# Graph network with two edge convolutions: the edge sums in two float32r parts instead of three bfloat16 ones

### Which function is being tuned?

```
def edgeconv(x, src, dst, wa, ba, g, be, rm, rv, wb, bb):
    x_i, x_j = x[dst], x[src]
    m = concatenate([x_i, x_j - x_i], axis=-1)
    m = relu(m @ wa.T + ba)
    m = (m - rm) * (g * rsqrt(rv + BN_EPS)) + be
    m = m @ wb.T + bb
    return segment_sum(m, dst, num_segments=N)

h = relu(edgeconv(x, ...layer 1...))
h = h / maximum(norm(h, axis=-1), 1e-12)
return layernorm(x + edgeconv(h, ...layer 2...))
```

### What was edited?

The messages are kept in two float32r parts, and the one-hot matrices are float32r. ScalarE writes the first part, VectorE subtracts it from the message and writes the second; a cast, a second subtraction and the tile `msg_rest` go. `edge_sums` runs two passes for each tile instead of three.

```diff
-        msg_part = sb("msg_part", [128, 2, 3, HALVES * C], BF16)
-        msg_rest = sb("msg_rest", [128, 2, HALVES * C])
-        onehot = sb("onehot", [128, 2, HALVES, SUB], BF16)
+        msg_part = sb("msg_part", [128, 2, 2, HALVES * C], F32R)
+        onehot = sb("onehot", [128, 2, HALVES, SUB], F32R)
...
                     for t in range(TILES):
-                        for k in range(3):
+                        for k in range(2):
                             last = nc.tensor.matmul(ps_z[0:PN, s, t * C:(t + 1) * C],
                                                     onehot[:, slot, s, t * PN:(t + 1) * PN],
                                                     msg_part[:, slot, k, s * C:(s + 1) * C],
-                                                    start=False, stop=(t == TILES - 1 and k == 2))
+                                                    start=False, stop=(t == TILES - 1 and k == 1))
...
-                    V.tensor_tensor(msg_rest[:, slot, :], ps_e[:, 2 * C:4 * C], msg_part[:, slot, 0, :],
-                                    ALU.subtract).then_inc(L["mrest_made"], 1)
+                    V.tensor_tensor(msg_part[:, slot, 1, :], ps_e[:, 2 * C:4 * C], msg_part[:, slot, 0, :].bitcast(F32),
+                                    ALU.subtract).then_inc(L["mout_made"], 1)
                     mark(0)
-                    dve.wait_ge(L["mrest_made"], i + 1)
-                    V.tensor_copy(msg_part[:, slot, 1, :], msg_rest[:, slot, :]).then_inc(L["mmid_made"], 1)
                     mark(1)
-                    dve.wait_ge(L["mmid_made"], i + 1)
-                    V.tensor_tensor(msg_part[:, slot, 2, :], msg_rest[:, slot, :], msg_part[:, slot, 1, :],
-                                    ALU.subtract).then_inc(L["mout_made"], 1)
```

More of the change, by code:

```diff
@@ L246, in layer @@
                     "xl_made", "loc_made", "onehot_made", "mout_made",
-                    "mrest_made", "mmid_made", "stats_made", "sums_min",
+                    "stats_made", "sums_min",
                     "root_inverted",
```

### Where does the old version spend its time?

One profiled execution on the slowest core, in us unless ns is written; L12 is line 12 of the kernel. 1 busy time (PEld: TensorE's weight loads), 2 busy tenths in 40 slices (PEclk: granted clock), 3 DMA queues, 4 the chain that ended last, 5 costly groups with the idle time before them and its releaser, 6 DMA issues.

```text
span 1658.5 us, 47074 instructions
## 1 busy us (share of the span) xinstructions
PE 1592.4 (96%) x14502; PEld 1509.4 (91%) x14502; DVE 1491.9 (90%) x6577; ACT 1229.0 (74%) x2888; POOL 1023.1 (62%) x1074
## 2 busy tenths in 40 slices
PE   2899999999999999999979999999999999999995
PEld 2799999999999999999969999999999999999995
DVE  7699989999899998999849999999999999999996
ACT  1566666666666666666638888888888888888886
POOL 3676666666666666666546666666666666666661
PEclk9899999999999999999979999999999999999998
DMA  2565555555555555555537777777777777777774
GB/s 54 178 200 171 177 170 174 179 177 176 169 176 176 176 168 177 177 177 177 162 123 231 244 238 241 242 241 240 242 243 240 241 240 241 241 243 239 242 240 137
DMA packets 215909, 330.93 MB, mean 200 GB/s; under 512 B 30031, under 2 KB 198225, under 8 KB 215848
## 3 DMA queue, kind: packets, MB, share of 16 engines
q1 hardware_dynamic: 181671, 259.50, 47.5%
q0 software_dynamic: 34176, 70.80, 16.5%
HBM read 227.17 MB, written 103.02 MB: 199 GB/s over the span
## 4 chain that ended last, share of the span: by engine, by line
PE 92%; POOL 2%; DVE 2%; DMA 2%; issue 1%; ACT 1%; SPq 0%; DVEq 0%; POOLq 0%
PE ps_z L603 20%; PE ps_u L577 16%; PE ps_z L613 15%; PE ps_x L558 10%; PE ps_e L566 8%; PE ps_e L588 7%; PE ps_g L550 7%; PE ps_e L567 7%; PE ps_e L585 2%; POOL gathered L462 2%; DMA gathered<-in_x_dram,edge_idx 1%; DVE packed L913 0%; DVE found L908 0%; ACT y_out L769 0%; DMA win_src_i<-in_src_dram,win_idx 0%
## 5 line engine op out<-in xcount | busy, mean ns | idle before, releaser
L462 POOL DMA_INDIRECT gathered<-in_x_dram,edge_idx x524 | 512.9, 979 | 288.9 <-PE ps_g L550 134.4
L462 POOL DMA_INDIRECT gathered<-h_dram,edge_idx x524 | 496.6, 948 | 305.5 <-PE ps_g L550 149.3
L603 PE MATMUL ps_z<-wp,act_t 128*128 128x128 f32 x3144 | 438.1, 276 | 0.8 <-DVE wp L1039 0.6
L603 PEld LDWEIGHTS ps_z<-wp,act_t 128*128 128x128 f32 x3144 | 393.8, 192 | 1.8 <-ACT act_t L747 1.0
L577 PE MATMUL ps_u<-x_part,wl_part 128*128 128x384 f32 x1572 | 368.9, 370 | 2.6 <-ACT x_part L729 1.8
L613 PE MATMUL ps_z<-msg_part,onehot 128*128 128x128 bf16 x4716 | 349.7, 219 | 2.2 <-DVE msg_part L1085 2.1
L769 ACT ACTIVATE y_out<-y_sum,shift,rinv 128x128 f32<-128x128 f32 x786 | 343.8, 493 | 0.9 <-DVE shift L1144 0.9
L613 PEld LDWEIGHTS ps_z<-msg_part,onehot 128*128 128x128 bf16 x4716 | 308.4, 98 | 9.7 <-DVE onehot L1073 3.1
L577 PEld LDWEIGHTS ps_u<-x_part,wl_part 128*128 128x128 f32 x1572 | 283.3, 190 | 17.3 <-ACT x_part L729 2.1
L1065 DVE TENSOR_TENSOR x_part<-ps_x,x_part 128x384 fp32r<-128x384 f32 x524 | 264.6, 547 | 3.1 <-ACT x_part L729 3.1
L747 ACT ACTIVATE act_t<-ps_u,cols 128x768 f32<-128x768 f32 x262 | 235.1, 897 | 15.7 <-PE ps_u L577 15.7
(11 more groups left out here) (127 smaller groups left out, 2076.6 us busy)
## 6 DMA issues: line engine op xcount, KB each, us to landing
x_in<-in_x_dram SPq DMA_DIRECT2D x131, 384.0 KB
h_dram<-y_out SPq DMA_DIRECT2D x131, 384.0 KB, 2.5
x_in<-h_dram SPq DMA_DIRECT2D x131, 384.0 KB, 4.7
res_in<-in_x_dram SPq DMA_DIRECT2D x131, 384.0 KB
out_dram<-y_out SPq DMA_DIRECT2D x131, 384.0 KB, 3.1
gathered<-in_x_dram,edge_idx POOLq DMA_INDIRECT x524
gathered<-h_dram,edge_idx POOLq DMA_INDIRECT x524
all_src_i<-in_src_dram SPq DMA_DIRECT2D x1, 488.3 KB
```

The source lines that it names most:

```text
L462: nc.gpsimd.indirect_dma_start(out=gathered[:, slot, k, :], out_offset=None, in_=IN[L.n], in_offset=bass.IndirectOffsetOnAxis(ap=edge_idx[ ...
L603: nc.tensor.matmul(ps_z[0:PN, s, t * C:(t + 1) * C], act_t[:, slot, at:at + PN], wp[:, n, :], start=(t == 0), stop=False)
```

### How fast was the old version?

| what | value |
|---|---|
| time, median of 3 runs | 1661.52 us (1659.96 to 1662.34) |
| the profiled execution's own time | 1660.4 us |
| its span | 1658.5 us |
| TensorE matmul busy | 1592.4 us (96%), 14502 instructions |
| TensorE weight load busy | 1509.4 us (91%) |
| VectorE busy | 1491.9 us (90%) |
| ScalarE busy | 1229.0 us (74%) |
| chain that ended last | PE 92%, of it line 603 20%, line 577 16%, line 613 15% |

### What was expected?

The prediction took TensorE to bound the kernel: 1661.5 us plus 87 us (0.33 us more a step for one-hot passes, 262 times) gave 1748 us, range 1720 to 1790.

### Faster or slower?

Run time went up by 3.8%.

The changed kernel took 1723.08 us, median of 4 runs (1721.5 to 1726.24), beside 1660.74 us for the kernel before: a ratio of 1.038, 95% interval 1.0367 to 1.0393, or 62 us more. The direction and the kind of cause were forecast, but the forecast rise was 87 us.

What follows compares the result with a forecast made beforehand.

Steps and rivals of the forecast that it cites:

- TensorE bounds the step and every pass is paid in full: TensorE, busy 96% of the span, makes 92% of the chain; one-hot products' cost counts in full, 262 times.
- The load and not the columns sets the pace of a narrow float32r pass, at 111 ns: One-hot passes over 128 columns: weight load cannot hide, so 111 ns each, where columns alone would give about 58 ns.
- the two worse cases that were named: One-hot passes: load and columns add up, or each runs like a float32 product, 222 ns; 2097 us, about one in ten.
- the case for faster: One-hot weight load hides after all, passes at about 60 ns: saves 73 us, ends at 1588 us; chance 0.14.
- The bfloat16 group costs 9 x 56 ns = 0.50 us, so the change adds 1.33 - 1.00 = 0.33 us a step, 87 us in all: One-hot products: two nine-pass groups a step, 1.00 us, become twelve passes at 111 ns, 1.33 us; 262 steps add 87 us.
- VectorE's savings do not come back as time: VectorE loses a cast and a 411 ns subtraction but has slack on the chain, so no time is gained.

### Why the forecast had the direction right and the size too large

**The cause of the slowdown.** The change made the weight load of every one-hot pass too long to hide behind 128 columns. The times fit one reading: a pass on TensorE starts when the columns of the pass ahead are through and its own weights are loaded, and the load begins about when the pass ahead starts (in the bfloat16 and float32 groups its record begins 2 ns behind that start). A bfloat16 load is hidden behind 128 columns, so such passes follow at 56 ns. A float32r load takes as long as a float32 one: its record went from 98 to 193 ns, and the passes follow at 112 ns. Twelve passes at 112 ns cost more than eighteen at 56. Shown by taking each side away: with 192 moving columns instead of 128 the time stayed at 1722.4 us, with 64 weight columns instead of 128 it fell from 1723.1 to 1596.2 us, and with 256 columns behind each load and half as many loads it fell to 1579.9 us. The number of passes alone would have paid: bfloat16 with two parts instead of three took 1577.0 us.

One count fits the first half of a step in all eight kernels. It runs from the start of the six float32 node passes to the second weights of the next edge product, with 112 ns for a pass behind a float32 or float32r load, 56 ns for a bfloat16 one, 61 ns for a float32r one with 64 weight columns (a fitted value; the records start 60 ns apart), 118 ns for a float32r one over 256 columns (as the records start) and 216 ns for a float32 pass over 256 columns:

| kernel | counted, us | read in the timeline, us |
|---|---|---|
| before: 6 x 112 + 8 x 56 + 112 + 2 x 216 | 1.66 | 1.66 |
| changed: 6 x 112 + 6 x 112 + 2 x 216 | 1.78 | 1.77 |
| bfloat16, two parts: 6 x 112 + 5 x 56 + 112 + 2 x 216 | 1.50 | 1.49 |
| float32r, 192 columns: as changed | 1.78 | 1.77 |
| float32r, 64 weight columns: 6 x 112 + 5 x 61 + 112 + 2 x 216 | 1.52 | 1.51 |
| float32r, 256 columns: 6 x 112 + 3 x 118 + 2 x 216 | 1.46 | 1.47 |
| float32r between the products: as changed | 1.78 | 1.77 |
| bfloat16 between the products: 6 x 112 + 3 x (2 x 56 + 112) + 2 x 216 | 1.78 | 1.77 |

Where a group of shorter passes ends with 112, that is its last pass, which is charged with the load of the float32 pass behind it.

The second half of a step, where the group is followed by the turn of the next step's gathered edges (four float32 transposes) and not by a product, has another sum. From the start of the node passes to the turn of the nodes, the kernel before and then the changed one:

```profile
1145.69 0.83 PE L603 MATMUL ps_z<-wp,act_t 128*128 128x128 f32 x6
1146.36 0.67 PE L613 MATMUL ps_z<-msg_part,onehot 128*128 128x128 bf16 x9
1146.86 0.61 PE L550 MATMUL ps_g<-ident,gathered 128*128 128x128 f32 x4
1147.30 0.82 PE L558 MATMUL ps_x<-ident,x_in 128*128 128x128 f32 x6
```

```profile
1147.18 0.83 PE L602 MATMUL ps_z<-wp,act_t 128*128 128x128 f32 x6
1147.77 0.87 PE L612 MATMUL ps_z<-msg_part,onehot 128*128 128x128 f32 x6
1148.47 0.62 PE L549 MATMUL ps_g<-ident,gathered 128*128 128x128 f32 x4
1148.93 0.82 PE L557 MATMUL ps_x<-ident,x_in 128*128 128x128 f32 x6
```

This half went from 1.61 to 1.75 us. As medians over all steps, it grew by 138 ns and the first half by 114 ns.

Point by point:

- *TensorE bounds the step and every pass is paid in full*: right. Six bfloat16 passes less a step gave 83 us, 53 ns each.
- *The load and not the columns sets the pace of a narrow float32r pass, at 111 ns*: right, but the number came in part by luck. It was taken from float32 passes over 128 columns, as if their loads alone held them up. Those passes cannot tell the load from the columns: two float32 passes over 256 columns take 0.43 us of the chain, 0.84 ns per column, so 128 float32 columns take 108 ns by themselves. That the float32r load takes 112 ns was shown only afterwards, by the wider and narrower passes. It is 112 ns, and the runs told above rule out the two worse cases that were named (load and columns added up, a narrow pass run like a whole float32 product). They rule out the case for faster too, a load that hides. The Trainium skill ("TensorE: Matmul & The Clock Gate", "LDWEIGHTS (loading the stationary operand)") gives a load as its weight columns divided by 1.2, in ns, whatever the number of rows. As an estimate from it, that is 107 ns for 128 and 53 ns for 64. The passes at 112 and 61 ns lie near it, 5 and 8 ns above. The Trainium skill (the same page, "Weight-path perf modes — Fast Weight Load (FWL) and DoubleRow") has a fast load for 128 weight columns of types other than float32. That the bfloat16 passes follow at 56 ns agrees, and by these traces float32r does not get it.
- *The bfloat16 group costs 9 x 56 ns = 0.50 us, so the change adds 1.33 - 1.00 = 0.33 us a step, 87 us in all*: this is the term that was mis-sized. The 0.50 us came from the chain, and the chain ends the group where its last pass lets go. In the first half of a step, the float32 product behind it still needs its own 112 ns load, and the last bfloat16 pass has only 53 ns of columns to hide it: 56 ns more, which the chain books on the group that follows. There the old group costs 8 x 56 + 112 = 560 ns and the new one 6 x 112 = 672 ns, 112 ns more and not 168. With the bfloat16 passes put in three short runs between float32 products instead of one long one, the same passes took 54 us more, 51 ns for each further exit from a short run. In the second half, leaving the bfloat16 group costs only 6 ns (the second transpose starts 115 ns behind the first, where 109 is the pace), so the old group costs 9 x 56 + 6 = 510 ns. The new one takes about 645 ns (a median of 1753 ns for this half, less 6 x 112 for the node passes and 4 x 109 for the transposes), its last pass being shorter than 112.
- *Both halves together* cost 114 + 138 = 252 ns more a step and not 2 x 168 = 336, and 262 x 252 ns = 66 us. Of the 22 us by which that is below 88, some 15 us are the hidden 56 ns of the first half (262 x 56 ns), the rest lies in the second half. The spans of the two profiled executions, 1658.5 and 1724.4 us, differ by just that; the medians of the times differ by 62 us, the profiled execution of the changed kernel being its slowest.
- *VectorE's savings do not come back as time*: right. Its busy time fell from 1491.9 to 1438.5 us, and its idle time ahead of the subtraction, waiting for ScalarE's first part, grew from 99.5 to 149.6 us.

That leaving a group costs time because of the next load, and not because the type changes, fits two more rows. The float32r passes with 64 weight columns start 60 ns apart, but the six take 410 ns ahead of a float32 product (a median stretch of 1514 ns, less 6 x 112 and 2 x 216), 50 ns more than 6 x 60. And the transposes, which cost only 6 ns to enter from bfloat16, have short load records, 141 ns where those of the products have 192. As an estimate from these rows, a load holds up the next pass by its record less some 80 ns: 192 - 80 = 112, 136 - 80 = 56 (60 was measured), 141 - 80 = 61 (56 + 6 = 62 was measured). By it the last float32r pass ahead of the transposes should take some 61 ns; it took about 85, and why is open.

### What carries over to other kernels?

Count a narrow pass by the longer of its columns and its weight load, and count the load of the pass behind a group as part of that group, by what that pass is: 56 ns ahead of a product here, 6 ns ahead of a transpose. Before reading a pace as the price of a load, check that the columns alone do not account for it. A wider type that saves passes pays only where the moving part is wide enough to cover its load: here float32r passes over 128 columns cost the same as over 192, so splitting into more bfloat16 parts (eighteen passes) beat fewer float32r ones (twelve). Where a group of short loads sits between long ones, keep it in one run: cut into three, it cost 54 us.

### What did the runs show of the hardware that was not expected?

- The record of a float32r pass behind a float32 one starts 0.08 us too early (0.59 instead of 0.67 us behind the start of six float32 passes), and the time is made up later. Over the whole stretch nothing is gained: 1.77 us whether there is one such seam or three.
- Half as many moving columns again (192 for 128) were free down to the noise, 1722.4 beside 1723.1 us.
- Shorter steps made another engine show on the chain. At 1580 us the issue of the gathers on GpSimd came to 6.7% of the chain from 1%, ahead of VectorE with 2%, which was busy 91% of the span; TensorE still made 82%.
- A load record is some 80 ns longer than the time by which the load holds up the next pass (192 against 112 ns, 136 against 60).
